# The order of the query groups in a fused attention and feed-forward kernel: long and short by turns, or two and two

### What is the reference?

```python
latent_kv = x @ w_kv_down
kv = latent_kv @ w_kv_up                       # k, v: 16 heads x 64
q = x @ w_q
att = softmax(where(causal, q k^T * 64 ** -0.5, -inf))
x = layernorm(x + (att v) @ w_out)

gate, up = fp4(x) @ fp4(w_gate).T, fp4(x) @ fp4(w_up).T    # 352 wide
x = layernorm(x + fp4(silu(gate) * up) @ fp4(w_down).T)
```

### What does the change do?

The groups of every pair come in the sequence 4, 5, 0, 1, 6, 7, 2, 3 where it was 4, 0, 5, 1, 6, 2, 7, 3. Groups that share a buffer of probabilities (4 and 6, 5 and 7, 0 and 2, 1 and 3) still stand four places apart. The lists of steps of all engines are laid out anew from this sequence, as are the order of the runs, of the feed-forward parts and of the stores. The computation is the same.

```diff
-ORDER = [4, 0, 5, 1, 6, 2, 7, 3]
+ORDER = [4, 5, 0, 1, 6, 7, 2, 3]
```

### What did one profiled run look like?

How to read it: one execution, slowest core, us unless ns; L and a number is a source line. 1 busy time by engine, 2 the same in 40 slices (tenths; PEclk the granted TensorE clock), 3 DMA queues, 4 the chain that set the end, 5 groups by cost and what they waited for, 6 DMA issues and landing times.

```text
span 974.3 us, 25097 instructions
## 1 busy us (share of the span) xinstructions
PE 868.7 (89%) x9993; PEld 547.0 (56%) x9993; DVE 732.7 (75%) x1623; ACT 636.8 (65%) x1804; POOL 421.4 (43%) x687
## 2 busy tenths in 40 slices
PE   6799999999999999999999999999999999993634
PEld 3466566555665565556665665556555665662423
DVE  3857777876688777877787768867887789988784
ACT  4857676876688667776777768756786678741110
POOL 1165454435343634563454434353446345532121
PEclk9989999999999999999999999999999999997776
DMA  3000000000000000000000000000000000000000
GB/s 87 3 2 2 7 2 7 2 2 7 7 2 1 7 7 2 3 6 2 7 2 1 8 8 2 1 7 7 1 2 2 5 2 2 2 7 11 6 11 11
DMA packets 10113, 6.44 MB, mean 7 GB/s; under 512 B 784, under 2 KB 10000, under 8 KB 10000
## 3 DMA queue, kind: packets, MB, share of 16 engines
q1 hardware_dynamic: 9088, 4.31, 1.6%
q10 hardware_dynamic: 912, 0.54, 0.2%
HBM read 3.75 MB, written 1.05 MB: 5 GB/s over the span
## 4 chain that ended last, share of the span: by engine, by line
PE 83%; DVE 7%; issue 4%; ACT 3%; POOL 2%; DMA 1%; POOLq 0%; SPq 0%; DVEq 0%
PE y_ps L893 25%; PE bank L849 24%; PE bank L874 16%; PE bank L826 6%; PE bank L907 3%; PE bank L836 3%; PE bank L957 2%; ACT probs L593 2%; PE bank L975 2%; DVE negmax L667 2%; DVE turned L660 1%; PE bank L965 1%; POOL x_lat L555 1%; POOL probs L545 1%; DMA resid<-in_L_attn_x_dram 1%
## 5 line engine op out<-in xcount | busy, mean ns | idle before, releaser
L545 POOL TENSOR_SCALAR probs<-probs,scales 128x512 f32<-128x512 f32 (+3 forms) x640 | 389.4, 634 | 428.1 <-DVE scales L696 421.4
L593 ACT ACTIVATE probs<-bank,negmax 128x512 f32<-128x512 f32 (+3 forms) x640 | 393.7, 629 | 31.9 <-DVE negmax L667 26.5
L667 DVE TENSOR_REDUCE negmax<-bank 128x1 f32<-128x512 f32 (+3 forms) x640 | 353.4, 601 | 62.9 <-PE bank L857 43.1
L849 PE MATMUL bank<-kT,qT 64*128 64x512 f32 (+3 forms) x1280 | 306.6, 560 | 10.5 <-ACT probs L593 5.8
L893 PE MATMUL y_ps<-turned,v 128*64 128x256 f32 (+1 forms) x2304 | 256.5, 371 | 0.8 <-DVE turned L660 0.4
L660 DVE COPY turned<-bank 128x512 f32<-128x512 f32 (+1 forms) x288 | 185.5, 655 | 66.7 <-PE bank L874 65.5
L874 PEld LDWEIGHTS bank<-ident,probs 64*128 64x128 f32 x4352 | 168.8, 141 | 115.3 <-issue 105.4
L579 ACT COPY turned<-bank 128x512 f32<-128x512 f32 (+1 forms) x288 | 158.5, 565 | 109.3 <-PE bank L874 106.8
L874 PE MATMUL bank<-ident,probs 64*128 64x64 f32 x4352 | 192.7, 228 | 30.4 <-issue 25.7
L893 PEld LDWEIGHTS y_ps<-turned,v 128*64 128x64 f32 x2304 | 158.6, 137 | 100.0 <-issue 30.3
L593 ACT ACTIVATION_READ_ACCUMULATOR probs<-bank,negmax 128x1 f32 x640 | 133.1, 208 | 0.0
(11 more groups left out here) (93 smaller groups left out, 559.5 us busy)
## 6 DMA issues: line engine op xcount, KB each, us to landing
resid<-in_L_attn_x_dram SPq DMA_DIRECT2D x2, 512.0 KB, 5.2
out_dram<-ffn SPq DMA_DIRECT2D x8, 128.0 KB, 1.8
w_qp<-in_L_attn_w_q_dram SPq DMA_DIRECT2D x8, 64.0 KB, 1.9
w_kp<-in_L_attn_w_kv_up_dram SPq DMA_DIRECT2D x8, 64.0 KB, 2.0
w_vp<-in_L_attn_w_kv_up_dram SPq DMA_DIRECT2D x8, 64.0 KB, 2.0
w_op<-in_L_attn_w_out_dram SPq DMA_DIRECT2D x8, 64.0 KB, 1.7
probs<-in_L_ffn_w_down_dram ACTq DMA_DIRECT2D x1, 176.0 KB, 5.9
probs<-in_L_ffn_w_gate_dram ACTq DMA_DIRECT2D x1, 128.0 KB, 3.9
```

The source lines that it names most:

```text
L545: pool.tensor_scalar(row, row, scales[:, g, t, h, c:c + 1], 1.0, ALU.mult, ALU.mult).then_inc(rows_scaled, 1)
L593: act.activation(probs_of[g][:, t, h, a:a + m], banks[bank_of(use, h)][:, 0:m], ACT.Exp, bias=negmax[:, g, t, h, c:c + 1], scale=1.0, accu ...
L667: dve.tensor_reduce(negmax[:, g, t, h, c:c + 1], banks[bank_of(use, h)][:, 0:m], AX.X, ALU.max, negate=True).then_inc(max_ready, 1)
L849: ins = pe.matmul(into[h][:, 0:m], qT[rows, i * P:(i + 1) * P], kT[rows, a:a + m], start=True, stop=not end)
```

### How fast was the old version?

| | |
|---|---|
| median of 3 runs | 978.3 us (976.39 to 978.69) |
| profiled execution, its own time | 976.15 us |
| its span | 974.3 us |
| TensorE matmul busy | 868.7 us, 89% |
| VectorE busy | 732.7 us, 75% |
| ScalarE busy | 636.8 us, 65% |
| GpSimd busy | 421.4 us, 43% |
| chain that ended last | TensorE 83%, VectorE 7%, issue 4%, ScalarE 3% |
| mean granted TensorE clock | 0.965 |

### What was expected?

The prediction took TensorE to set the time through the seven middle pairs, busy 115.5 of 120 us. It summed 978.3 + 1 (pairs) + 2 (end) = 981 us, range 971 to 993.

### What happened to the run time?

New time over old: 1.0129, so slower.

| | before | after |
|---|---|---|
| median, us | 977.35 (976.15 to 978.69) | 990.59 (986.53 to 990.90) |
| ratio to before, 95% interval | | 1.0129 (1.0115 to 1.0144) |
| span of the profiled execution, us | 974.3 | 988.7 |
| mean granted TensorE clock | 0.965 | 0.953 |
| TensorE, VectorE, ScalarE busy, us | 868.7, 732.7, 636.8 | 880.0, 737.8, 632.3 |

What follows compares the result with a forecast made beforehand.

Steps and rivals of the forecast that it cites:

- The middle pairs: Seven middle pairs of heads: three y_ps boundaries close together and softmax of 6 and 7 cost 0 to 0.3 us a pair, 1 us in all.
- The end: Last pair and after: second sum some 14 us later, the next three at about old times; 2 us of VectorE time lost.
- The loop of feed-forward parts: After attention: steps end 15.1 us apart, on VectorE at 15.9 of 20 us; the loop pays the lost 2 us at its end.
- The strongest way to the other side: Feed-forward loop: second group finishes its first half earlier, loop begins 8 us sooner, 971 us; faster had chance 0.25.

### Why the direction was right and the size was not

The forecast was 981 us: 1 us lost in the middle pairs and 2 us at the end. The kernel took 990.6, which is 13.2 us over the 977.4 of before, more than four times the 3 us of the sum. That the range of 971 to 993 held it is owed to the width of the range, and not to the terms of the sum. The largest chance, 0.45, stood on slower; within a margin of 2% the two kernels count as the same, which had 0.30.

**The main cause.** The new sequence makes the list scheduler set a few steps in worse places, and two of these places stop TensorE; behind the stop its clock fell to 0.50 in the last pair of heads and in three of the others. One is in the last pair of heads: an exponential between two silu gates makes ScalarE load its function table four times, and TensorE stops for 3.56 us. With the gate copied in place of silu, so that no table is loaded there, the changed kernel took 983.3 us in place of 990.6. The other is in pairs 2 to 6: VectorE's small steps for one group's row scales stand ahead of the next group's maxima, and TensorE stops for 1.47 us in each pair. With these steps moved behind the first maxima, and nothing else changed, the kernel took 983.5 us. A third place, a step for feed-forward part 3 that stands behind the sum of part 2 (parts counted from 0), is shown by traces alone. With all three places mended (so without silu in the output) the changed kernel took 976.1 us, its trace 6.6 us less in the middle pairs, 4.9 less in the last pair and 2.6 less behind it. That is 0.9967 of the time before, where the kernel before with the gate copied took 1.0007. So the sequence with better lists costs nothing in sum.

- **The middle pairs were to lose 0 to 0.3 us each, since three changes of the single bank y_ps fall close together.** The size was too small and the reason wrong: from 80 to 880 us TensorE shows no wait for y_ps. A pair takes 104.6 us where it took 104.0, and 106.2 where the clock falls, which it did in three of the six pairs 1 to 6; with 103.2 us for pair 1, that is 6.6 us in all. Half of the stop comes from VectorE's four small steps for the row scales of group 2, which stood ahead of group 3's maxima: with these moved the stop fell from 1.47 to 0.73 us and the six pairs took 4.8 us less. The forecast had no term for a clock that falls behind a stop. In this kernel a stop of 1.5 us was followed by 3 to 4 us at 1.2 GHz in three pairs, and by nothing in two others with the same instructions.
- **The end was to lose 2 us of VectorE's time, with the second sum some 14 us later and the next three at about their old times.** It lost 4.4 us in the last pair and 6.8 us behind it. The second sum came at 809.1 us where 808 was forecast. The later sums did not keep their times: group 6's came at 853.6 us, 14.5 later. Of these, 3.2 us came with the pairs ahead; from the pair's start it took 74.1 us where it had taken 62.8, and with the gate copied 69.0. So the table loads make 5.1 of these 11.3 us, and the rest goes with the new sequence. As a whole the last pair took 97.8 us with the gate copied, where it took 102.7, and 98.3 in the kernel before. There three loads cost nothing: the old sequence with the gate copied took 977.9 us, with silu 977.0. The forecast had no term for ScalarE's tables, though the profile before shows three loads in the last pair.
- **The loop of feed-forward parts was taken to keep its step of about 15 us and only to pay the 2 us at its end.** That VectorE's work for it comes later was right, and the work left when attention ends did grow by about what was forecast, from 70.7 to 72.6 us of VectorE's time. But the loop paid 6.8 us. From the last sum to the hidden values of part 3 it took 24.7 us where it had taken 18.3: VectorE had 3.4 us more to do in that stretch, and idled 3.0 us more, with the input of part 3 in its list behind the sum of part 2. With part 3's input moved ahead of that sum the extra idle time went, and the stretch from the last sum to the end took 103.1 us in place of 106.5 in the trace; by the timed runs, 987.2 to 997.3 us, the gain is not shown. With the three places mended that stretch is still 103.9 us against 99.7.
- **The beginning was left out of the sum**, and it gave back 3.4 us. Before, in the first pair the row scales of group 4 stood in VectorE's list behind all maxima of group 5, and TensorE waited 4.6 us for GpSimd's scaling, with the clock at 0.50 behind it. After, they stand 6.3 us sooner, the wait is gone, and the clock stays at 1.00 from 40 to 60 us. It is the same kind of cause as in the middle pairs, with the opposite sign.
- **The strongest way to the other side**, a list in which the second feed-forward part goes ahead of the first's hidden values and the loop starts sooner, did not come about: the second part's input was ready at 863.2 us, where it had been ready at 841.1.

### What carries over to other kernels?

Where one constant feeds a greedy list scheduler, the change is the lists that come out, not the constant: lay out both lists and compare them at the few places where an engine is tight. Look there for functions of two tables interleaved on ScalarE, for small dependent steps ahead of the work that frees TensorE's banks (or so far behind it that the next engine waits, as in the first pair here), and for a step that another part's chain now stands before. A short stop of TensorE should be priced with the clock that may fall after it, 1.6 us for each fall here, and a dependence that is cheap in one order can be dear in the next.

### What did the runs show of the hardware?

- Five pairs with the same instructions took 104.6 us (two) or 106.2 us (three), and the difference is the granted clock, 0.50 for between 3 and 4 us after a stop of TensorE of 1.47 us. It does not look like plain chance: in four traces with this stop (the changed kernel, that with the gate copied, that with the place in the tail mended, and that with the last pair in the old sequence) the clock fell in pairs 4 and 5 each time, in pair 6 twice, and in pairs 2 and 3 never. The Trainium skill, page "TensorE: Matmul & The Clock Gate", section "What's actually happening", says that the window of the clock's monitor is free-running and does not reset when a kernel starts. That would let the same stop be followed by a fall in one pair and not in the next, as is seen here; why the same pairs were hit in four traces is open, and no run tests it.
- Each load of ScalarE's table took 1.28 us, in both kernels and at every place. In the old sequence removing the three in the last pair changed nothing (1.0007 of before, 0.9995 to 1.0019); in the new one, with the five there removed, the time fell by 7.3 us, of which the trace shows 4.9 us in the pair that held them, and 1.6 us as a fall of the clock that did not come in another pair.
